# A pre-norm decoder block on one core: where the FFN's weights are loaded, cast and split in the last attention slots

## The chip, the core and the metric

One core of a Trainium2 chip runs the whole block in one launch. The metric is the device time of a run in microseconds (us). The engines are named as the profile names them: PE (TensorE), with its weight loads as PEld, DVE (VectorE), ACT (ScalarE), POOL (GpSimd) and SP (SyncE, which here only issues DMAs).

## What is computed

One decoder block on x (8 batches of 128 tokens, width 512), in float32:

```python
x = x + gelu(layernorm(x) @ (w1·w2 * sparse_mask) + b2)
x = x + attention(layernorm(x), ctx)       # 32 query heads, 8 key/value heads of 128, RoPE, then wo
h = layernorm(x)
gate = silu(h @ tile(w1q).T + 0.5 * h @ a1.T @ b1.T)
up   =      h @ tile(w3q).T + 0.5 * h @ a3.T @ b3.T
x = x + (gate*up) @ tile(w2q).T + 0.5 * (gate*up) @ a2.T @ b2.T
```

w1q and w3q are 1376 x 128 and w2q is 512 x 344; each is used four times side by side. The low-rank factors a and b have rank 2.

## The kernel before, in words

Products in float32 precision are made of three passes: each operand is cast to a high part (fp32r), the rest is a low part, and PE does high·high, low·high and high·low (the helper `three`, lines 258 to 260). So each weight needs a cast (ACT) and a subtraction for its low part (POOL).

**Attention** runs in 64 slots, one for each pair of key/value group and batch, and two slots more that drain the pipeline. In slot n PE makes the scores of slot n (line 521), projects queries or keys of later slots while there are any (up to slot 58), transposes the probabilities of slot n-1 (line 532), multiplies the attention output of slot n-2 by wo (`three`, 12 matmuls), and multiplies the probabilities of slot n-1 by the values. The order within a slot is written out by hand for each engine, and each engine works in order:
- ACT: `o_h` (line 792), the high part of the output of slot n-2; `pT_h` (764), the transposed probabilities of slot n-1; four exponentials (804).
- DVE: `o_l` (1046), `nmx` and the mask (1063), `pT_l` (1034), the reciprocal of the row sums (1082), the addition to the residual `xres` (1092). Slots 59 to 65 also have the third norm's statistics of one batch each, which end in `vep`, variance plus epsilon (920).
- POOL: `pr` (1258), the probabilities times the reciprocal, on which PE's next transposes wait; then weight splits, or RoPE's additions (1229).

**The last slots** (TAIL is 58, SLOTS is 64) prepare the FFN beside attention. The third norm of batch b goes in three steps: `vep` on DVE, the power -1/2 on POOL (`inverse_c`, 1274), and `norm_c` on ACT (749, 756), which writes `xn3`; PE transposes it a slot later (508), ACT copies it to `xc` (744). The FFN's weights lie over the memory of attention's operands (xT, wq, the stream's ring `stg`, cT), so their loads wait until those are done with. SP (lines 400 to 414) waits for the last projection, the last value product and the last chunk of the stream, and then issues `a_raw`, `g1_raw`, `g3_raw`, `bg_raw`, `bu_raw`, `a2c`, and a little later the three loads of the down weights. ACT casts (`weights_hi`, lines 766 to 784): w1q in slot 60 behind the exponentials, w3q in slot 61, the stack `bg` in 62 and `bu` in 63 ahead of the exponentials, and the down weights in slot 64. `norm_c` stands near the start of slots 60 to 65, ahead of `pT_h` and the exponentials. POOL does the power behind `pr` in each slot, the low parts of w1q and w3q in slots 61 and 62, those of the stacks in 63 and 64, and those of the down weights behind all slots.

**The FFN.** Behind slot 65 come 24 up tiles: two halves of 512 tokens, each with three rows of tiles t of four quarters j, tile i of a half having t = i//4 and j = i%4. For each, PE does eight matmuls into two banks (`up`; gate and up sides, and the two low-rank stacks, line 598), ACT a silu (832), DVE the product `gate` (1121), POOL the sum `gsum` over j (1331, for j = 1, 2, 3); DVE and ACT weigh the product for the low-rank sum (1134, 1138, 844), and POOL adds a part of it (`add_second`, 1319). PE's tile i+2 waits for the product of tile i. Behind each four tiles ACT casts the sum (`split_gs`, 854) and DVE takes its low part (1144). In ACT's program that cast stands behind the silu of tiles 4, 8 and 12 (then 17, 20, 24), ahead of the silu of the next tile. The down product (`down_rows`, 258 to 260, and `down_lora`, 631) of the first four batches stands behind up tile 17, that of the others at the end. DVE adds the residual and SP stores.

Of the kernel before, what the change touches and what calls it, by code (L numbers as in the profile page):

```python
# [21 lines left out]
P = 128  # L22
# [6 lines left out]
FF = 1376  # L29
# [58 lines left out]
def decoder_block(nc, stream, x, mask, consts, spmask, b2, w1q, w3q, w2q, a_cols, bg_rows, bu_rows,  # L88
                  a2_cols, b2_rows, out):
    with ExitStack() as ctx:  # L90
        def sem(name):
            return ctx.enter_context(nc.semaphore(name))

        def sb(scope, name, shape, dt=F32):
            return scope.enter_context(nc.sbuf_tensor(name, shape, dt))
# [80 lines left out]
        g3_l = sb(r1, "g3_l", [P, FF], F32R)  # L176
        g1_raw = sb(r1, "g1_raw", [P, FF])
        g3_raw = sb(r1, "g3_raw", [P, FF])
# [5 lines left out]
        r2 = ExitStack()  # L184
        bg_raw = sb(r2, "bg_raw", [STK, FF])
        bu_raw = sb(r2, "bu_raw", [STK, FF])
# [53 lines left out]
        womm, accd = sem("womm"), sem("accd")  # L240
        in_ff = [sem(f"in_ff{i}") for i in range(4)]
        g_hi, g_lo, shifted = sem("g_hi"), sem("g_lo"), sem("shifted")
# [19 lines left out]
        def f(ap):  # L262

            return ap.bitcast(F32)
# [102 lines left out]
        def _(sp):  # L367
# [30 lines left out]


            sp.wait_ge(tile_mm, TE * 2 * KV)  # L400
            sp.wait_ge(vmm, SLOTS // 2)
            sp.wait_ge(chunk_lo, NCH - CH_A)
            sp.dma_start(a_raw[:], a_cols.rearrange("(k p) c -> p k c", p=P)).then_inc(in_ff[0], 16)
            sp.dma_start(g1_raw[:], w1q).then_inc(in_ff[0], 16)
            sp.dma_start(g3_raw[:], w3q).then_inc(in_ff[0], 16)
            sp.dma_start(bg_raw[:], bg_rows).then_inc(in_ff[1], 16)
# [18 lines left out]
        def _(pe):  # L425
# [144 lines left out]
            def lora_in(hf):  # L570
                pe.wait_ge(in_ff[0], 3 * 16)
                pe.wait_ge(t3_out, 4 * hf + 4)
                for k in range(KC):
                    mm = pe.matmul(ps[0:STK, 3 + hf, :], a_raw[:, k, :], xc[:, k, :], start=(k == 0),
                                   stop=(k == KC - 1))
                mm.then_inc(umm, 1)
# [35 lines left out]
            def down_rows(b, t):  # L612

                if t == 0:
                    if b == 0:
                        pe.wait_ge(g2_lo, 1)
                    if 2 <= b < 6:
                        pe.wait_ge(outd, b - 1)
                    if b >= 6:
                        pe.wait_ge(gated, 2 * UPS - 1)  # L620
                pe.wait_ge(gs_lod, FT * (b // 4) + t + 1)
                rows = min(P, FQ - t * P)
                cols = slice((b % 4) * S, (b % 4 + 1) * S)
                three(pe, ps[:, down_bank[b], :], gs_h[0:rows, t, cols], gs_l[0:rows, t, cols],
                      g2_h[0:rows, t, :], g2_l[0:rows, t, :], t == 0, False)
# [53 lines left out]
        def _(act):  # L679
# [85 lines left out]

            def weights_hi(n):

                if n == TAIL + 2:
                    act.wait_ge(in_ff[0], 3 * 16)
                    act.copy(g1_h[:], g1_raw[:]).then_inc(g_hi, 1)  # L770
                if n == TAIL + 3:
                    act.copy(g3_h[:], g3_raw[:]).then_inc(g_hi, 1)
                if n == TAIL + 4:
                    act.wait_ge(in_ff[1], 2 * 16)
                    act.copy(bg_s[:], bg_raw[:]).then_inc(bs_hi, 1)
                if n == TAIL + 5:
                    act.copy(bu_s[:], bu_raw[:]).then_inc(bs_hi, 1)
                if n == SLOTS:
                    act.wait_ge(womm, SLOTS - B)
                    act.wait_ge(in_ff[2], 3 * 16)  # L780
                    act.copy(bd_s[:], bd_raw[:]).then_inc(bd_hi, 1)
                    act.copy(g2_h[:, 0:FT - 1, :], g2_raw[:, 0:FT - 1, :])
                    act.copy(g2_h[0:FQ - (FT - 1) * P, FT - 1, :], g2_raw[0:FQ - (FT - 1) * P, FT - 1, :])\
                       .then_inc(g2_hi, 1)

            def slot(n, turn=None):
# [6 lines left out]
                if TAIL + 3 <= n <= SLOTS:  # L793
                    split_c(n - TAIL - 3)
                if n >= TAIL + 2:
                    norm_c(n - TAIL - 2)
                if 1 <= n <= SLOTS:
                    split_p(n - 1, turn)
                if n >= TAIL + 3:
                    weights_hi(n)  # L800
                if n < SLOTS:
# [5 lines left out]
                    last.then_inc(expd, 1)  # L807
                if n == TAIL + 2:
                    weights_hi(n)
                for c in chunks_of(n):  # L810
# [65 lines left out]
            split_sum(0)  # L876
            split_c(4)
            load_table(ACT.Silu)
            act.wait_ge(in_ff[3], 16)
            for i in range(2 * UPS):  # L880
                silu(i)
                if i < 2:
                    norm_c(6 + i)
                if not alone(i):
# [9 lines left out]
                if i == 7:  # L894
                    split_sum(1)
                if i == UPS + 4:
                    split_v(0)
# [312 lines left out]
        def _(pool):  # L1210
# [66 lines left out]
            def stack_lo(stk, raw, src, count, done):  # L1277
# [4 lines left out]
                pool.wait_ge(done, 1)  # L1282

            for n in tail_slots:
                slot(n)
                if n >= TAIL + 1:
                    inverse_c(n - TAIL - 1)
                if TAIL + 3 <= n <= TAIL + 4:

                    i = n - TAIL - 3  # L1290
                    hi, lo, raw = ((g1_h, g1_l, g1_raw), (g3_h, g3_l, g3_raw))[i]
                    pool.wait_ge(g_hi, i + 1)
                    for piece in range(2):
                        cols = slice(piece * FF // 2, (piece + 1) * FF // 2)
                        pool.tensor_tensor(lo[:, cols], raw[:, cols], f(hi[:, cols]), ALU.subtract)\
                            .then_inc(g_lo, 1)
                if n == TAIL + 5:
                    pool.wait_ge(powd, B // 2 + B + n - TAIL)
                    stack_lo(bg_s, bg_raw, bs_hi, 1, bg_lod)
                if n == SLOTS:  # L1300
                    pool.wait_ge(powd, B // 2 + B + n - TAIL)
                    stack_lo(bu_s, bu_raw, bs_hi, 2, bu_lod)
            inverse_c(B - 1)
            pool.wait_ge(womm, SLOTS)
            pool.wait_ge(g2_hi, 1)
            pool.tensor_tensor(g2_l[:, 0:FT - 1, :], g2_raw[:, 0:FT - 1, :],
                               f(g2_h[:, 0:FT - 1, :]), ALU.subtract)
            r = FQ - (FT - 1) * P
            pool.tensor_tensor(g2_l[0:r, FT - 1, :], g2_raw[0:r, FT - 1, :],
                               f(g2_h[0:r, FT - 1, :]), ALU.subtract).then_inc(g2_lo, 1)  # L1310
            pool.wait_ge(g2_lo, 1)
            stack_lo(bd_s, bd_raw, bd_hi, 1, bd_lo)

# [9 lines left out]
            for i in range(2 * UPS):  # L1323
# [9 lines left out]
                if not alone(i) and i % UPS != 1 and i != LATE:  # L1333
                    add_second(i)
            add_second(LATE)

# [83 lines left out]
```

## Time and profile before

| | |
|---|---|
| time, median of 3 runs | 723.83 us (723.80 to 723.88) |
| time of the profiled execution | 723.44 us |
| its span, first to last instruction | 721.7 us |
| mean granted TensorE clock | 0.999 |
| busy share of the span | PE 97%, PEld 81%, DVE 68%, ACT 43%, POOL 49% |

Matmuls overlap, so PE's busy share is high even where it does not work at its best; where PE waits is read from the waits, and from the starts of its instructions. In a timeline row the first number is the start in us from the span's start and the second the duration; the bracket tells how long the engine stood idle ahead of it and who ended that.

### The profile page before, as it was taken

To read this page: it belongs to the slowest core of one execution; us is meant where nothing else is said; L and a number is where in the kernel's file an instruction comes from. 1 tells how busy PE (TensorE), PEld (TensorE's weight loads), DVE (VectorE), ACT (ScalarE), POOL (GpSimd) and SP (SyncE) were. 2 spreads that over 40 slices of the span, in tenths; PEclk is the share of its full clock that TensorE was granted. 3 is DMA by queue.
4 is the path that set the end of the run, shared out by engine and by line. 5 is a ranking of instruction groups with operands and counts; after the bars stand their busy time and mean duration, and the time that the engine had idled before them with its cause. 6 is when DMAs were issued, how large, how long until landed. Compare 5 with 4: busy or idle time off the path is not lost. (4 is left out here: it accounts for less than half of the span.)

```text
span 721.7 us, 11824 instructions
## 1 busy us (share of the span) xinstructions
PE 701.8 (97%) x3634; PEld 583.6 (81%) x3634; DVE 491.2 (68%) x1294; ACT 308.9 (43%) x917; POOL 353.5 (49%) x300
## 2 busy tenths in 40 slices
PE   8689999999999999999999999999999999999997
PEld 7577888888888888888888888888888887766675
DVE  6977766666666566667666666676666567679956
ACT  5642334343544342434343434343444335975431
POOL 1698534353546243536452425464434243577633
PEclk9999999999999999999999999999999999999999
DMA  8523111111111010101110111021101007000011
GB/s 302 177 87 89 45 31 30 31 44 30 45 45 44 30 29 30 44 29 44 44 53 21 29 30 44 29 52 47 48 16 30 1 1 199 1 1 1 0 59 58
DMA packets 19774, 35.50 MB, mean 49 GB/s; under 512 B 2651, under 2 KB 3931, under 8 KB 19731
## 3 DMA queue, kind: packets, MB, share of 16 engines
q1 hardware_dynamic: 19731, 35.01, 16.2%
q8 instruction: 17, 0.28, 0.2%
q14 instruction: 26, 0.21, 0.1%
HBM read 32.91 MB, written 2.10 MB: 49 GB/s over the span
## 5 line engine op out<-in xcount | busy, mean ns | idle before, releaser
L1258 POOL TENSOR_TENSOR pr<-pr,rc 128x512 f32<-128x512 f32 x64 | 66.6, 1041 | 293.9 <-DVE rc L1082 293.9
L764 ACT CAST pT_h<-ps 128x512 fp32r<-128x512 f32 x64 | 37.5, 585 | 240.9 <-PE ps L532 240.9
L1034 DVE TENSOR_TENSOR pT_l<-ps,pT_h 128x512 fp32r<-128x512 f32 x64 | 44.2, 691 | 104.7 <-ACT pT_h L764 104.6
L258 PE MATMUL ps<-wo_h,o_h 128*128 128x512 f32 x256 | 106.5, 416 | 1.2 <-DVE o_l L1046 1.0
L1229 POOL TENSOR_TENSOR qr<-qr,rot 128x512 f32<-128x512 f32 x80 | 102.6, 1290 | 9.9 <-DVE rot L988 9.9
L258 PE MATMUL ps<-xT_h,wq_h 128*128 128x512 f32 x256 | 104.1, 407 | 0.8 <-DVE rot L988 0.7
L804 ACT ACTIVATE pr<-pr,nmx 128x128 f32<-128x128 f32 x256 | 99.8, 393 | 11.8 <-DVE nmx L1063 11.8
L260 PE MATMUL ps<-xT_h,wq_l 128*128 128x512 f32 x256 | 100.4, 392 | 0.0
L260 PE MATMUL ps<-wo_h,o_l 128*128 128x512 f32 x256 | 100.2, 391 | 0.0
L259 PE MATMUL ps<-wo_l,o_h 128*128 128x512 f32 x256 | 100.2, 391 | 0.0
L259 PE MATMUL ps<-xT_l,wq_h 128*128 128x512 f32 x256 | 99.7, 389 | 0.0
L521 PEld LDWEIGHTS ps<-qr 128*128 128x128 f32 x512 | 66.9, 191 | 5.2
L521 PE MATMUL ps<-qr 128*128 128x128 f32 x512 | 67.4, 274 | 0.0
L985 DVE TENSOR_TENSOR qr<-ps,cst 128x512 f32<-128x512 f32 x80 | 55.3, 691 | 14.2 <-PE ps L260 13.1
L1063 DVE CUSTOM_DVE_ANT_0 pr<-ps,maskq 128x128 f32<-128x128 f32 x256 | 58.6, 285 | 2.9 <-issue 2.9
L258 PEld LDWEIGHTS ps<-wo_h,o_h 128*128 128x128 f32 x256 | 48.2, 188 | 11.3 <-DVE o_l L1046 2.6
L260 PEld LDWEIGHTS ps<-wo_h,o_l 128*128 128x128 f32 x256 | 48.0, 188 | 11.1
L260 PEld LDWEIGHTS ps<-xT_h,wq_l 128*128 128x128 f32 x256 | 48.0, 188 | 10.5
L258 PEld LDWEIGHTS ps<-xT_h,wq_h 128*128 128x128 f32 x256 | 48.2, 188 | 10.0 <-issue 1.8
L987 DVE TENSOR_TENSOR rot<-ps,cst 64x512 f32<-64x512 f32 x80 | 55.4, 693 | 1.1
L988 DVE TENSOR_TENSOR rot<-ps,cst 64x512 f32<-64x512 f32 x80 | 54.7, 684 | 1.1
L259 PEld LDWEIGHTS ps<-xT_l,wq_h 128*128 128x128 f32 x256 | 48.3, 189 | 8.5
(156 smaller groups left out, 1514.1 us busy)
## 6 DMA issues: line engine op xcount, KB each, us to landing
stg<-in_stream SPq DMA_DIRECT2D x96, 256.0 KB, 2.7
xres<-in_x SPq DMA_DIRECT2D x8, 256.0 KB, 7.2
out<-ost SPq DMA_DIRECT2D x7, 256.0 KB, 2.0
spm<-in_spmask SPq DMA_DIRECT2D x1, 1024.0 KB, 8.2
g_raw<-in_w1q SPq DMA_DIRECT2D x1, 688.0 KB, 4.6
g_raw<-in_w3q SPq DMA_DIRECT2D x1, 688.0 KB, 7.8
bg_raw<-in_bg_rows SPq DMA_DIRECT2D x1, 516.0 KB, 8.7
bu_raw<-in_bu_rows SPq DMA_DIRECT2D x1, 516.0 KB, 11.2
```

The source lines that it names most:

```text
L258: pe.matmul(dst, a_hi, b_hi, start=first, stop=False)
L259: pe.matmul(dst, a_hi, b_lo, start=False, stop=False)
L260: return pe.matmul(dst, a_lo, b_hi, start=False, stop=last)
L521: mm = pe.matmul(scores[:, n % 2, h, :], qr[:, n // 4 % 2, 1 + h, cols], qr[:, n // 4 % 2, 0, cols], start=True, stop=True)
L804: last = act.activation(pr[:, n % 2, h, :], pr[:, n % 2, h, :], ACT.Exp, bias=nmx[:, n % 2, h:h + 1], scale=-1.0, accum_out=rs[:, n % 2, h ...
L985: dve.tensor_tensor(qr[:, half % 2, e, :].rearrange("p (b s) -> p b s", b=4), src, table(0, DK, cosT), ALU.mult)
L987: dve.tensor_tensor(dst[0:h], src[h:DK], table(h, DK, sinT), ALU.mult)
L988: dve.tensor_tensor(dst[h:DK], src[0:h], table(0, h, sinT), ALU.mult).then_inc(rope_mul, 1)
L1034: dve.tensor_tensor(pT_l[:], ps[:, 4, :], f(pT_h[:]), ALU.subtract).then_inc(pT_lod, 1)
L1063: last = dve.tensor_tensor_reduce(pr[:, n % 2, h, :], scores[:, n % 2, h, :], maskq[:, b, :], -1.0, HIGHEST, ALU.add, ALU.min, nmx[:, n % ...
L1229: pool.tensor_tensor(qr[:, half % 2, e, :], qr[:, half % 2, e, :], rot[:, t % 2, :], ALU.add)\
L1258: pool.tensor_tensor(pr[:, n % 2], pr[:, n % 2], rc[:, n % 2, :].rearrange("p (h a) -> p h a", a=1) .to_broadcast([P, HG, P]), ALU.mult).t ...
```

## The change

- SP loads `g1_raw` (w1q) as soon as the last chunk of the stream has been split, to a place over the stream's ring; `bg_raw` takes its old place. Behind the wait for the last projection come `g3_raw`, `a_raw`, `bg_raw`, `bu_raw`, `a2c`.
- ACT casts w1q in slot 58 behind the exponentials and w3q in slot 59 ahead of them. The stacks are cast in halves, ahead of the exponentials of slots 60 to 63. The casts of the down weights go behind the silus of up tiles 8, 9 and 10. `norm_c` of batch b goes from the start of slot 60+b to the end of slot 59+b; batch 6 comes ahead of the table load for silu and batch 7 behind the silu of tile 0.
- POOL does the power ahead of `pr`. The low parts of w1q and w3q follow slots 58 and 59, those of the stacks slots 62 and 64. The low parts of the down weights go behind the additions of up tiles 9, 10 and 11, one row of tiles each, and that of their low-rank stack behind tile 13.

```diff
@@ -174,7 +174,7 @@
-        g1_raw = sb(r1, "g1_raw", [P, FF])
+        bg_raw = sb(r1, "bg_raw", [STK, FF])
...
         r2 = ExitStack()
-        bg_raw = sb(r2, "bg_raw", [STK, FF])
+        g1_raw = sb(r2, "g1_raw", [P, FF])
...
@@ -397,12 +397,12 @@
                     load_chunk(4 * RING + r, turn, stream[bass.ds(place, 1)].rearrange("a p n -> (a p) n"))
...
+            sp.wait_ge(chunk_lo, NCH - CH_A)
+            sp.dma_start(g1_raw[:], w1q).then_inc(in_g1, 16)
             sp.wait_ge(tile_mm, TE * 2 * KV)
             sp.wait_ge(vmm, SLOTS // 2)
-            sp.wait_ge(chunk_lo, NCH - CH_A)
+            sp.dma_start(g3_raw[:], w3q).then_inc(in_ff[0], 16)
             sp.dma_start(a_raw[:], a_cols.rearrange("(k p) c -> p k c", p=P)).then_inc(in_ff[0], 16)
-            sp.dma_start(g1_raw[:], w1q).then_inc(in_ff[0], 16)
-            sp.dma_start(g3_raw[:], w3q).then_inc(in_ff[0], 16)
             sp.dma_start(bg_raw[:], bg_rows).then_inc(in_ff[1], 16)
             sp.dma_start(bu_raw[:], bu_rows).then_inc(in_ff[1], 16)
             sp.dma_start(a2c[:], a2_cols).then_inc(in_ff[3], 16)
@@ -568,7 +568,7 @@
...
             def lora_in(hf):
-                pe.wait_ge(in_ff[0], 3 * 16)
+                pe.wait_ge(in_ff[0], 2 * 16)
                 pe.wait_ge(t3_out, 4 * hf + 4)
                 for k in range(KC):
                     mm = pe.matmul(ps[0:STK, 3 + hf, :], a_raw[:, k, :], xc[:, k, :], start=(k == 0),
@@ -613,7 +613,7 @@
 
                 if t == 0:
                     if b == 0:
-                        pe.wait_ge(g2_lo, 1)
+                        pe.wait_ge(g2_lo, FT)
                     if 2 <= b < 6:
                         pe.wait_ge(outd, b - 1)
                     if b >= 6:
@@ -763,25 +763,34 @@
                     act.wait_ge(pv, at(m, BODY, turn))
                 act.copy(pT_h[:], ps[:, 4, :]).then_inc(pT_hid, 1)
 
-            def weights_hi(n):
-
-                if n == TAIL + 2:
-                    act.wait_ge(in_ff[0], 3 * 16)
-                    act.copy(g1_h[:], g1_raw[:]).then_inc(g_hi, 1)
-                if n == TAIL + 3:
-                    act.copy(g3_h[:], g3_raw[:]).then_inc(g_hi, 1)
-                if n == TAIL + 4:
-                    act.wait_ge(in_ff[1], 2 * 16)
-                    act.copy(bg_s[:], bg_raw[:]).then_inc(bs_hi, 1)
-                if n == TAIL + 5:
-                    act.copy(bu_s[:], bu_raw[:]).then_inc(bs_hi, 1)
-                if n == SLOTS:
+            def gate_up_hi(i):
+
+                if i == 0:
+                    act.wait_ge(in_g1, 16)
+                    act.wait_ge(tile_mm, TE * 2 * KV)
+                else:
+                    act.wait_ge(in_ff[0], 2 * 16)
+                hi, raw = ((g1_h, g1_raw), (g3_h, g3_raw))[i]
+                act.copy(hi[:], raw[:]).then_inc(g_hi, 1)
+
+            def stack_hi(i):
+
+                act.wait_ge(in_ff[1], 2 * 16)
+                stk, raw = ((bg_s, bg_raw), (bu_s, bu_raw))[i // 2]
+                cols = slice(i % 2 * FF // 2, (i % 2 + 1) * FF // 2)
+                act.copy(stk[:, cols], raw[:, cols]).then_inc(bs_hi, 1)
+
+            def down_hi(i):
+
+                if i == 0:
                     act.wait_ge(womm, SLOTS - B)
                     act.wait_ge(in_ff[2], 3 * 16)
+                    act.copy(g2_h[:, 0:FT - 1, :], g2_raw[:, 0:FT - 1, :]).then_inc(g2_hi, 1)
+                elif i == 1:
+                    rows = FQ - (FT - 1) * P
+                    act.copy(g2_h[0:rows, FT - 1, :], g2_raw[0:rows, FT - 1, :]).then_inc(g2_hi, 1)
+                else:
                     act.copy(bd_s[:], bd_raw[:]).then_inc(bd_hi, 1)
-                    act.copy(g2_h[:, 0:FT - 1, :], g2_raw[:, 0:FT - 1, :])
-                    act.copy(g2_h[0:FQ - (FT - 1) * P, FT - 1, :], g2_raw[0:FQ - (FT - 1) * P, FT - 1, :])\
-                       .then_inc(g2_hi, 1)
 
             def slot(n, turn=None):
                 if n >= 2:
@@ -792,12 +801,12 @@
                     act.copy(o_h[:], ps[:, 5, :]).then_inc(o_hid, 1)
                 if TAIL + 3 <= n <= SLOTS:
                     split_c(n - TAIL - 3)
-                if n >= TAIL + 2:
-                    norm_c(n - TAIL - 2)
                 if 1 <= n <= SLOTS:
                     split_p(n - 1, turn)
-                if n >= TAIL + 3:
-                    weights_hi(n)
+                if n == TAIL + 1:
+                    gate_up_hi(1)
+                if TAIL + 2 <= n < TAIL + 6:
+                    stack_hi(n - TAIL - 2)
                 if n < SLOTS:
                     act.wait_ge(masked, at(n + 1, BODY, turn))
                     for h in range(HG):
@@ -805,8 +814,10 @@
                                               bias=nmx[:, n % 2, h:h + 1], scale=-1.0,
                                               accum_out=rs[:, n % 2, h:h + 1])
                     last.then_inc(expd, 1)
-                if n == TAIL + 2:
-                    weights_hi(n)
+                if n == TAIL:
+                    gate_up_hi(0)
+                if TAIL + 1 <= n <= SLOTS:
+                    norm_c(n - TAIL - 1)
                 for c in chunks_of(n):
                     chunk(c, turn)
                 if makes_values(n):
@@ -875,12 +886,13 @@
                 slot(n)
             split_sum(0)
             split_c(4)
+            norm_c(6)
             load_table(ACT.Silu)
             act.wait_ge(in_ff[3], 16)
             for i in range(2 * UPS):
                 silu(i)
-                if i < 2:
-                    norm_c(6 + i)
+                if i == 0:
+                    norm_c(7)
                 if not alone(i):
                     weigh(i)
                 if i == UPS:
@@ -893,6 +905,8 @@
                     split_c(7)
                 if i == 7:
                     split_sum(1)
+                if 8 <= i < 11:
+                    down_hi(i - 8)
                 if i == UPS + 4:
                     split_v(0)
                 if i == UPS + 5:
@@ -1281,35 +1295,36 @@
                     .then_inc(done, 1)
                 pool.wait_ge(done, 1)
 
+            def gate_up_lo(i):
+
+                hi, lo, raw = ((g1_h, g1_l, g1_raw), (g3_h, g3_l, g3_raw))[i]
+                pool.wait_ge(g_hi, i + 1)
+                for piece in range(2):
+                    cols = slice(piece * FF // 2, (piece + 1) * FF // 2)
+                    pool.tensor_tensor(lo[:, cols], raw[:, cols], f(hi[:, cols]), ALU.subtract)\
+                        .then_inc(g_lo, 1)
+
+            def down_lo(t):
+
+                rows = min(P, FQ - t * P)
+                pool.wait_ge(g2_hi, t // (FT - 1) + 1)
+                pool.tensor_tensor(g2_l[0:rows, t, :], g2_raw[0:rows, t, :], f(g2_h[0:rows, t, :]),
+                                   ALU.subtract).then_inc(g2_lo, 1)
+
             for n in tail_slots:
-                slot(n)
                 if n >= TAIL + 1:
                     inverse_c(n - TAIL - 1)
-                if TAIL + 3 <= n <= TAIL + 4:
-
-                    i = n - TAIL - 3
-                    hi, lo, raw = ((g1_h, g1_l, g1_raw), (g3_h, g3_l, g3_raw))[i]
-                    pool.wait_ge(g_hi, i + 1)
-                    for piece in range(2):
-                        cols = slice(piece * FF // 2, (piece + 1) * FF // 2)
-                        pool.tensor_tensor(lo[:, cols], raw[:, cols], f(hi[:, cols]), ALU.subtract)\
-                            .then_inc(g_lo, 1)
-                if n == TAIL + 5:
-                    pool.wait_ge(powd, B // 2 + B + n - TAIL)
-                    stack_lo(bg_s, bg_raw, bs_hi, 1, bg_lod)
+                slot(n)
+                if TAIL <= n < TAIL + 2:
+                    gate_up_lo(n - TAIL)
+                if n == TAIL + 4:
+                    pool.wait_ge(normd, n + 1)
+                    stack_lo(bg_s, bg_raw, bs_hi, 2, bg_lod)
                 if n == SLOTS:
                     pool.wait_ge(powd, B // 2 + B + n - TAIL)
-                    stack_lo(bu_s, bu_raw, bs_hi, 2, bu_lod)
+                    stack_lo(bu_s, bu_raw, bs_hi, 4, bu_lod)
             inverse_c(B - 1)
             pool.wait_ge(womm, SLOTS)
-            pool.wait_ge(g2_hi, 1)
-            pool.tensor_tensor(g2_l[:, 0:FT - 1, :], g2_raw[:, 0:FT - 1, :],
-                               f(g2_h[:, 0:FT - 1, :]), ALU.subtract)
-            r = FQ - (FT - 1) * P
-            pool.tensor_tensor(g2_l[0:r, FT - 1, :], g2_raw[0:r, FT - 1, :],
-                               f(g2_h[0:r, FT - 1, :]), ALU.subtract).then_inc(g2_lo, 1)
-            pool.wait_ge(g2_lo, 1)
-            stack_lo(bd_s, bd_raw, bd_hi, 1, bd_lo)
 
             def add_second(i):
                 hf, t, j, rows = up_of(i)
@@ -1332,6 +1347,11 @@
                                        ALU.add).then_inc(gsd, 1)
                 if not alone(i) and i % UPS != 1 and i != LATE:
                     add_second(i)
+                if 9 <= i < 9 + FT:
+                    down_lo(i - 9)
+                if i == 13:
+                    pool.wait_ge(gsd, 3 * (i // 4) + 1)
+                    stack_lo(bd_s, bd_raw, bd_hi, 1, bd_lo)
             add_second(LATE)
...
```

## Rows read from the trace of the kernel before

**Rows 1.** Waits of PE, stretch 480 to 722 us: who waited, total us, times, longest.
```profile
PE ps L532 <- POOL pr L1258: 2.3, 3, 1.5
```

**Rows 2.** PE's timeline, slots 60, 61 and 64: start, duration, what, idle before and releaser.
```profile
608.94 0.50 PE L258 MATMUL ps<-wo_h,o_h 128*128 128x512 f32 x1
...
614.50 0.50 PE L258 MATMUL ps<-wo_h,o_h 128*128 128x512 f32 x1
...
633.12 0.50 PE L258 MATMUL ps<-wo_h,o_h 128*128 128x512 f32 x1
```

**Rows 3.** POOL's timeline, slots 58 to 62.
```profile
602.53 1.26 POOL L1229 TENSOR_TENSOR qr<-qr,rot 128x512 f32<-128x512 f32 x1 [0.98 <-DVE rot L988]
...
618.81 1.04 POOL L1258 TENSOR_TENSOR pr<-pr,rc 128x512 f32<-128x512 f32 x1 [5.54 <-DVE rc L1082]
619.81 0.55 POOL L1274 TENSOR_TENSOR rstd<-vep,cst 128x1 f32<-128x1 f32 x1
620.33 3.31 POOL L1295 TENSOR_TENSOR g_l<-g_raw,g_h 128x688 fp32r<-128x688 f32 x2
625.09 1.04 POOL L1258 TENSOR_TENSOR pr<-pr,rc 128x512 f32<-128x512 f32 x1 [1.45 <-DVE rc L1082]
```

**Rows 4.** ACT's timeline, slots 60 and 62.
```profile
607.58 0.58 ACT L792 CAST o_h<-ps 128x512 fp32r<-128x512 f32 x1 [1.28 <-PE ps L260]
...
620.39 0.29 ACT L749 ACTIVATE shift<-nmean,rstd 128x1 f32<-128x1 f32 x1 [0.58 <-POOL rstd L1274]
620.72 0.82 ACT L756 ACTIVATE xn<-xres,shift,rstd 128x512 f32<-128x512 f32 x1
621.44 0.56 ACT L764 CAST pT_h<-ps 128x512 fp32r<-128x512 f32 x1
621.91 1.34 ACT L775 CAST bg_s<-bg_raw 96x1376 fp32r<-96x1376 f32 x1
```

**Rows 5.** DVE's timeline, slots 59 and 60.
```profile
603.09 0.68 DVE L1046 TENSOR_TENSOR o_l<-ps,o_h 128x512 fp32r<-128x512 f32 x1
...
606.13 0.14 DVE L920 TENSOR_SCALAR vep<-mv 128x1 f32<-128x1 f32 x1
...
608.19 0.69 DVE L1046 TENSOR_TENSOR o_l<-ps,o_h 128x512 fp32r<-128x512 f32 x1 [0.61 <-ACT o_h L792]
```

**Rows 6.** DMA issues: tile, queue, count, size each, median us from issue to landing.
```profile
g_raw<-in_w1q SPq DMA_DIRECT2D x1, 688.0 KB, 4.6
```

**Rows 7.** SP's timeline: when the first FFN load is issued.
```profile
597.63 0.39 SPq L403 DMA_DIRECT2D a_raw<-in_a_cols  x1
```

**Rows 8.** DVE's timeline in the up stage: tiles 3, 9 and 17.
```profile
652.60 0.69 DVE L1121 TENSOR_TENSOR gate<-ps,sil 128x512 f32<-128x512 f32 x1 [0.65 <-POOL gsum L1331]
...
669.59 0.68 DVE L1144 TENSOR_TENSOR gs_l<-gsum,gs_h 128x512 fp32r<-128x512 f32 x1
...
686.43 0.69 DVE L1121 TENSOR_TENSOR gate<-ps,sil 128x512 f32<-128x512 f32 x1 [1.19 <-ACT sil L832]
```

**Rows 9.** ACT's timeline in the up stage: tile 9, and ahead of tile 13.
```profile
667.05 0.59 ACT L832 ACTIVATE sil<-ps 88x512 f32<-88x512 f32 x1 [0.74 <-PE ps L598]
...
675.66 0.62 ACT L854 CAST gs_h<-gsum 88x512 fp32r<-88x512 f32 x1
```

**Rows 10.** POOL's timeline in the up stage: tiles 9 to 11, and 13 to 15.
```profile
669.76 1.66 POOL L1331 TENSOR_TENSOR gsum<-gsum,gate 88x512 f32<-88x512 f32 x1 [3.82 <-DVE ps L1138]
...
672.63 2.72 POOL L1331 TENSOR_TENSOR gsum<-gsum,gate 88x512 f32<-88x512 f32 x2
678.89 4.51 POOL L1331 TENSOR_TENSOR gsum<-gsum,gate 128x512 f32<-128x512 f32 x3 [3.54 <-DVE ps L1134]
```

**Rows 11.** PE's timeline in the up stage: the start of tile 15.
```profile
677.55 0.50 PE L258 MATMUL ps<-xs_h,g_h 128*128 128x512 f32 x1 [0.71 <-DVE gate L1121]
```

**Rows 12.** Stretches: length, busy us (instructions) of PE, PEld, DVE, ACT, POOL; PEclk; DMA share; GB/s.
```profile
19.20:22.20 3.00, 0.00 (x0) 0.00 (x0) 3.00 (x6) 2.71 (x5) 0.00 (x0) 1.00 1.11 347
22.20:25.00 2.80, 2.79 (x12) 2.34 (x13) 2.80 (x5) 1.91 (x4) 1.30 (x2) 1.00 0.40 148
```

More of the change, by code:

```diff
@@ L240, in decoder_block @@
         womm, accd = sem("womm"), sem("accd")
-        in_ff = [sem(f"in_ff{i}") for i in range(4)]
+        in_g1, in_ff = sem("in_g1"), [sem(f"in_ff{i}") for i in range(4)]
         g_hi, g_lo, shifted = sem("g_hi"), sem("g_lo"), sem("shifted")
```

## The prediction

> **What bounds the kernel now.** I read the page's busy shares, then PE's waits over the last 240 us, then the timelines of the five engines there. PE sets the time nearly everywhere; its longest wait in the last slots is for POOL's scaling of the probabilities, 2.3 us in three waits [rows 1]. PE's wo product starts at 608.94, 614.50 and 633.12 in slots 60, 61 and 64 [rows 2]: one period of 5.56, then three that take 18.62 together. The cause is a ring of work that returns to itself once a slot. From the scaling at 618.81 POOL goes to the power (1.00 later), ACT to the norm's shift (0.58), `xn3` (0.33), `pT_h` (0.72) and the stack's cast (0.47), and from the cast's start it takes 3.18 over exponentials and reciprocal to the scaling at 625.09: 6.28 in all [rows 3, 4]. Later, in the up stage, PE waits for DVE's product ahead of tile 15 [rows 11].
>
> **The tail without the ring.** The power now goes ahead of the scaling, and `norm_c` goes behind the exponentials. The power, the norm and half of each stack's cast leave the path from transposes to scaling. What is late next is a second ring, from one `o_h` to the next: to `o_l` 0.61 [rows 4, 5], from `o_l` to `vep` 3.04 as in slot 59 [rows 5], then a hand-over, then power to shift 0.58, shift to `xn3` 0.33, `xn3` to ACT's next instruction 0.72 [rows 3, 4]. That is 5.28 without the hand-over. DVE starts 0.03 after ACT's `o_h` ends [rows 4, 5], and `vep` lasts 0.14, so the hand-over is near 0.2; with up to 0.3 the ring is 5.5 to 5.6, about PE's own 5.56. I take 5.58. From the wo product of slot 60 to that of slot 64 it was 24.18 [rows 2], and 4 x 5.58 is 22.32: **-1.86**. If ACT's order, which has hardly any slack left, costs 0.1 more a slot, it is -1.46; below 5.56 a slot PE can't go, so -1.94 is the other end.
>
> **The early casts.** w1q is loaded earlier and cast behind slot 58's exponentials, where ACT was idle 1.28 ahead of its next work in the like place of slot 60 [rows 4]; the cast of the same width takes 1.34 [rows 4]. Without that cover it would cost 1.3. w3q and `a_raw` now have to land for slot 59. They are issued at about 597.6 as before [rows 7]; they are the bytes that were ahead of w1q's landing, 4.6 after its issue [rows 6], so I take 602.7. `xn3` can't start before the power, so even 1 us of lateness on ACT there would hide behind POOL (next part). The stacks land earlier than before, since one load has left their queue. These edits go in at zero, bounds 0 and 1.3.
>
> **POOL in slot 59.** w1q's two subtractions stand behind slot 58 on POOL, with the power of batch 0 and the scaling of slot 59 queued behind them. They start when RoPE's last addition ends, at 602.53 + 1.26, and take 3.31 [rows 3]: the power starts near 607.05, though `vep` is ready at 606.27 [rows 5]. The shift follows at 607.63, `xn3` at 607.96, and ACT is free at 608.68. But ACT's order now has `o_h` of slot 60 behind that norm, and it started at 607.58 [rows 4]. `o_l` and PE's wo product of slot 60 move with it: **+1.10**. The scaling itself ends near 608.7, which alone would cost PE about 0.45; `o_h` ends later. Bounds: 0.5, if POOL's subtractions run faster here, and 1.6. w3q's subtractions end near 611.9, before the next `vep`, and those of `bg` (slot 62) and `bu` (slot 64) fit between two powers.
>
> **The start of the up stage.** The low parts of the down weights stood ahead of POOL's first sums; DVE waited 0.65 for one at tile 3 [rows 8]. PE has two tiles of lead, so part of this was hidden: bounds 0 and -0.65, I take **-0.2**, nearer to nothing since PE's wait for a product that the rows show stands ten tiles further on [rows 11]. The norms of batches 6 and 7 and the table load lie in ACT's time before tile 0 and PE's transposes of them come behind tiles 3 and 5: zero, bounds 0 and 0.3.
>
> **ACT's casts at tiles 8 to 10.** The widest has 1024 columns; by the 1.34 for 1376 columns it takes 1.0 [rows 4]. ACT was idle 0.74 ahead of silu 9 [rows 9], so that silu comes 0.1 to 0.3 late. PE's tile 12 waits for product 10, so bounds are 0 and 0.3; I take **+0.1**.
>
> **POOL at tiles 9 to 13.** This is where the price is. POOL was idle 3.82 ahead of its sum of tile 9 [rows 10], but the subtractions come behind that sum and cannot use this. Order now: sum 9, part 9, subtraction, sum 10, subtraction, sum 11, subtraction. ACT's cast `gs_h` of this row waits for sum 11, and silu 13 is queued behind it on ACT; silu 13 releases product 13, which releases PE's tile 15. Before, sum 11 ended at 672.63 + 2.72 = 675.35 [rows 10] and the cast started at 675.66 [rows 9]: 0.31 of slack. Two subtractions of 512 columns add 2 x 1.25 (RoPE's addition of 512 took 1.26, and 688 columns took 3.31/2, which scales to 1.23 [rows 3]). Sums 10 and 11 no longer wait for each other, 2.72 against 2 x 1.28, which gives back 0.15. Net 2.50 - 0.31 - 0.15 = **+2.05** on PE's tile 15, and it stays, since the chain from product 13 to tile 16 is as long as before. Bounds: 1.2, if the sums start earlier against PE than before, and 3.7 (second rival). The third subtraction falls into the 3.54 that POOL waits ahead of sum 13; that of the stack (1.3 at most) makes sum 15 late, which ended at 683.40 [rows 10], while product 17, which needs it, started at 686.43, and then for silu's sake [rows 8]: zero, with 3 us of cover.
>
> **The sum.** -1.86 + 1.10 - 0.2 + 0.1 + 2.05 = +1.19. The profiled execution took 723.44, so 724.63 against itself; it lies 0.39 below the median of 723.83, which gives **725.0**. About 0.2%, or 1.45 us, is what a measurement of this kernel can tell from no change.
>
> **Rivals.** (1) POOL's subtractions at tiles 9 to 11 hide: if sum 9 comes so much earlier that ACT's cast waits no longer than before, the term of 2.05 goes and 723.83 - 0.86 = 723.0 is left. For it speaks POOL's idle time of 3.82 and 3.54 there [rows 10]; against it that program order puts the work behind sum 9, which waits for DVE's weighing, tied to PE's tile 9.
>
> (2) Slower: POOL's four operations between part 9 and sum 11 are stretched. Sum 9 took 1.66 where 1.26 is usual, while DVE's `gs_l` at 669.59 ran beside it [rows 3, 8, 10]. Four times 0.40 is 1.6: +2.8, 726.6. It decides where DVE takes two operands from SBUF in this stretch. Of DVE's work there only `gs_l` does, at its start; products and weighing read PSUM, and sums 10 and 11 took 2.72 beside them. The Trainium skill's "GPSIMD Engine Reference", section "Key points", says that POOL shares its SBUF interfaces with DVE and is slowed by DVE instructions with two SBUF inputs. Sum 9's 1.66 agrees with that; by this rule the four would stay at their usual length here.
>
> (3) PE's clock falls in the wait ahead of tile 15, which would grow to about 2.7 us. Twelve matmuls take 2.79 at a granted clock of 1.00 [rows 12]; a tile of eight takes 1.9, and twice that at the level of 1.2 GHz. One such tile makes +3.1, 726.9. Against it: PE stood still for the whole 3.00 us from 19.2 to 22.2 and the granted clock stayed at 1.00, which is 2.4 GHz, then and after [rows 12]. The Trainium skill's "TensorE: Matmul & The Clock Gate", section "HAM oscillation — how this bites in real kernels", says that idle gaps of PE let the clock fall. By that rule alone such a wait is a risk; the row shows a longer one without it.
>
> (4) The last slots keep their 6.28: another ring, through ACT's order, takes the place of the first. Then -1.86 falls away: +3.05, 726.9. The sum of 5.5 to 5.6 speaks against it.
>
> (5) Neither price is paid, neither in slot 60 nor at tile 15: -1.96, 721.9. This would need POOL to finish both lots of subtractions in its idle time, which program order forbids twice.
>
> **How the numbers follow.** The forecast has 0.60, with a range of its own of +0.5 to +1.9 from the bounds above; a third of it (0.19) lies over 1.45. Rival 1 has 0.13, rival 2 0.12, rival 3 0.04, rival 4 0.05, rival 5 0.06. Slower: 0.19 + 0.12 + 0.04 + 0.05 = 0.40. Faster is rival 5 alone, 0.06. The rest, 0.54, is within 0.2%. The range goes from 722.9, which takes in rival 1, to 726.6, rival 2; rivals 3 to 5, 0.15 together, are left out.
>
> **What the profile after would show.** Right: periods of 5.5 to 5.6 between wo products from slot 61 on; `o_h` of slot 60 behind `xn3`, about 1.1 late against slot 59; no wait of PE for the scaling from slot 61 on; one new wait of PE ahead of tile 15, 2.5 to 3 us long, with ACT's `gs_h` released by POOL's sum just before. Wrong: `o_h` of slot 60 released by PE; the wait ahead of tile 15 still under 1 us; ACT idle for a DMA in slot 59; a granted clock below 1.00 behind tile 15.

## The result, and the profile after

The changed kernel takes 727.06 us (median of 4 runs, 725.77 to 727.82) against 723.82 for the kernel before in the same comparison; the ratio is 1.0045, 95% interval 1.0031 to 1.0058. It is slower, and the time lies above the range that was given. The profiled execution took 725.77 us, with a span of 723.7. It reached the wo product of slot 58 0.61 earlier than the profiled execution of before (597.19 against 597.80). That difference is there before anything that was changed, so the stretches below are compared by differences within a run.

PE's waits from 480 us on, in the changed kernel (us in total, times, longest), show where PE stands still now. The scaling by POOL has nearly left the list [rows 1]; DVE's product `gate` is now first, with one wait of 2.7:

```profile
PE ps L258 <- DVE gate L1135: 3.4, 3, 2.7
PE ps L258 <- DVE o_l L1060: 2.4, 3, 1.0
PE ps L532 <- POOL pr L1272: 0.2, 1, 0.2
```

PE's timeline gives the starts of the wo products of slots 60, 61 and 64; these answer to [rows 2]:

```profile
609.41 0.50 PE L258 MATMUL ps<-wo_h,o_h 128*128 128x512 f32 x1 [0.71 <-DVE o_l L1060]
...
614.97 0.50 PE L258 MATMUL ps<-wo_h,o_h 128*128 128x512 f32 x1
...
631.66 0.50 PE L258 MATMUL ps<-wo_h,o_h 128*128 128x512 f32 x1 [0.71 <-DVE o_l L1060]
```

From slot 60 to slot 64 it is 22.25 now, 24.18 before: -1.93. Slot 60 itself is late. POOL's and ACT's timelines show why; the power waits behind the two subtractions, the shift behind the power, and `o_h` behind the norm:

```profile
603.15 3.32 POOL L1304 TENSOR_TENSOR g_l<-g_raw,g_h 128x688 fp32r<-128x688 f32 x2
606.43 0.55 POOL L1288 TENSOR_TENSOR rstd<-vep,cst 128x1 f32<-128x1 f32 x1
```

```profile
607.01 0.29 ACT L749 ACTIVATE shift<-nmean,rstd 128x1 f32<-128x1 f32 x1 [1.32 <-POOL rstd L1288]
607.34 0.81 ACT L756 ACTIVATE xn<-xres,shift,rstd 128x512 f32<-128x512 f32 x1
608.06 0.57 ACT L801 CAST o_h<-ps 128x512 fp32r<-128x512 f32 x1
```

Where `o_h` was released by PE [rows 4], it now starts 0.72 after `xn3` does, with no idle time between: it was ready and stood in line.

At the start of the up stage ACT's timeline has a stall that was not forecast. Between silu 0 and silu 1 the norm of batch 7 waits 1.37 for PE:

```profile
643.96 0.60 ACT L843 ACTIVATE sil<-ps 128x512 f32<-128x512 f32 x1 [1.05 <-PE ps L598]
644.60 0.29 ACT L749 ACTIVATE shift<-nmean,rstd 128x1 f32<-128x1 f32 x1
646.27 0.82 ACT L756 ACTIVATE xn<-xres,shift,rstd 128x512 f32<-128x512 f32 x1 [1.37 <-PE ps L508]
646.99 0.57 ACT L843 ACTIVATE sil<-ps 128x512 f32<-128x512 f32 x1
```

L508 is PE's transpose of batch 5. `xn3` has two buffers, batch 7 takes that of batch 5, and batch 5 is transposed behind up tile 1.

At tiles 9 to 13, POOL's timeline shows the subtractions (L1311) between the sums (L1346), and ACT's that `gs_h` waits for the last of them; compare [rows 9, 10]:

```profile
669.02 1.66 POOL L1346 TENSOR_TENSOR gsum<-gsum,gate 88x512 f32<-88x512 f32 x1 [4.08 <-DVE ps L1152]
670.64 1.29 POOL L1334 TENSOR_TENSOR lsec<-lsec,prod 88x512 f32<-88x512 f32 x1
671.88 1.30 POOL L1311 TENSOR_TENSOR g_l<-g_raw,g_h 128x512 fp32r<-128x512 f32 x1
673.13 1.31 POOL L1346 TENSOR_TENSOR gsum<-gsum,gate 88x512 f32<-88x512 f32 x1
674.38 1.31 POOL L1311 TENSOR_TENSOR g_l<-g_raw,g_h 128x512 fp32r<-128x512 f32 x1
675.64 1.29 POOL L1346 TENSOR_TENSOR gsum<-gsum,gate 88x512 f32<-88x512 f32 x1
```

```profile
674.45 0.59 ACT L871 COPY lora<-ps 128x512 f32<-128x512 f32 x1 [1.42 <-DVE ps L1152]
676.96 0.62 ACT L865 CAST gs_h<-gsum 88x512 fp32r<-88x512 f32 x1 [1.93 <-POOL gsum L1346]
677.49 0.59 ACT L843 ACTIVATE sil<-ps 128x512 f32<-128x512 f32 x1
```

Silu 13 at 677.49 gives product 13, and that gives PE's tile 15, which starts after 2.72 of idle time ([rows 11] had 0.71):

```profile
678.85 0.79 PE L258 MATMUL ps<-xs_h,g_h 128*128 128x512 f32 x1 [2.72 <-DVE gate L1135]
```

Then the clock. The stretches of the same profile (length, then busy us and instructions of PE, PEld, DVE, ACT and POOL, granted clock, DMA share, GB/s) have a granted clock of 0.50, TensorE's level of 1.2 GHz, for 3.4 us from just before tile 15 starts:

```profile
675.00:678.50 3.50, 1.13 (x5) 0.57 (x3) 1.16 (x3) 1.15 (x3) 3.15 (x3) 1.00 0.00 0
678.50:681.90 3.40, 3.05 (x7) 2.47 (x8) 3.40 (x6) 1.21 (x2) 1.64 (x1) 0.50 0.01 2
```

### The profile page after: what moved, and what is told of

Read it like the earlier page. It is cut to its first block, busy times and chain, and to the rows that moved or that the text cites. A ratio compares the mean times of both kernels' runs of the same rounds, so it can differ in the third digit from the quotient of the medians.

```text
span 723.7 us, 11827 instructions
## 1 busy us (share of the span) xinstructions
PE 705.2 (97%) x3634; PEld 586.7 (81%) x3634; DVE 489.9 (68%) x1294; ACT 309.4 (43%) x919; POOL 353.8 (49%) x301
## 4 chain that ended last, share of the span: by engine, by line
PE 90%; DVE 4%; ACT 2%; issue 2%; POOL 2%; DMA 0%; DVEq 0%; ACTq 0%; POOLq 0%
PE ps L258 26%; PE ps L260 25%; PE ps L259 25%; PE ps L521 7%; PE ps L532 4%; PE ps L598 1%; PE ps L574 1%; PE ps L447 1%; POOL gsum L1346 1%; DVE xn L938 1%; PE ps L508 1%; DVE o_l L1060 0%; PE ps L608 0%; POOL g_l L1304 0%; ACT o_h L801 0%
## 5 line engine op out<-in xcount | busy, mean ns | idle before, releaser
L1060 DVE TENSOR_TENSOR o_l<-ps,o_h 128x512 fp32r<-128x512 f32 x64 | 43.9, 687 | 16.9 <-PE ps L521 6.3
```

## The experiments

Eight kernels ran, in two sessions of four, each beside the kernel before on one chip. In the first session (c1 to c4) the kernel before took 723.94 (27 runs), in the second 723.66 (32 runs). Every ratio is to the kernel before in the same session.

**c1_fill: work for PE in the wait.**

```diff
                 up(i)
+                if i == UPS + 2:
+                    for _ in range(10):
+                        pe.matmul(ps[:, 4, :], g1_h[:, 0:P], xs_h[:, 0:HALF], start=True, stop=True)
```

> The changed kernel with ten matmuls of 128x512 put in PE's program behind up tile 14, into a PSUM bank that is free there; their result is used by nobody. Theory (the wait of 2.7 us ahead of tile 15 is what lets the clock fall): PE has work in the wait, the granted clock stays at 1.00 from 675 to 690 us, tile 15 starts no later, and the time falls by 1 to 2 us against the changed kernel, to 725 to 726, with less spread. Rival (the clock falls for something else, or its fall costs nothing): the low stretch stays or the time stays at 726 to 728.

It took 725.64 (11 runs), ratio 1.0025 (1.0016 to 1.0035). In its profiled run PE's timeline has the ten matmuls (L659) ahead of tile 15, and the two stretches around the start of tile 15 keep a clock of 1.00, which is 2.4 GHz:

```profile
677.30 2.49 PE L659 MATMUL ps<-xs_h,g_h 128*128 128x512 f32 x10
680.22 0.50 PE L258 MATMUL ps<-xs_h,g_h 128*128 128x512 f32 x1 [0.43 <-DVE gate L1138]
...
682.72 0.50 PE L258 MATMUL ps<-xs_h,g_h 128*128 128x512 f32 x1 [0.36 <-DVE gate L1138]
```

```profile
676.00:680.00 4.00, 3.79 (x17) 2.73 (x15) 1.64 (x3) 1.49 (x3) 3.55 (x3) 1.00 0.00 0
680.00:683.50 3.50, 2.92 (x11) 2.10 (x12) 3.41 (x7) 1.80 (x3) 1.87 (x2) 1.00 0.01 2
```

Tile 15 starts 37.01 after tile 0, as in the changed kernel (37.00), so the filling made nothing later, and tile 16 follows after 2.50 in place of 3.36. Over whole runs the kernel is 1.70 over the kernel before, where the changed kernel was 3.24 over it, and 2.80 in a1_same below. The intervals of these overlap, and one profiled run at full clock proves little, since a1_same has one without the filling. The mean clocks say more: ten of the eleven runs here have 0.996 or more, of the changed kernel's thirteen (four in the result, nine in a1_same) only six. So the runs support the theory that work for PE in the wait keeps the clock up; they do not settle it.

**c2_down_early: POOL's subtractions ahead of the sums.**

```diff
-                if 9 <= i < 9 + FT:
-                    down_lo(i - 9)
+                if i == 8:
+                    down_lo(0)
+                    down_lo(1)
+                if i == 12:
+                    down_lo(2)
```

> The changed kernel with POOL's subtractions of the down weights moved ahead of the sums: two at tile 8, where POOL waits about 4 us, one at tile 12. Theory (two subtractions ahead of sum 11 delay gs_h, silu 13 and tile 15): the wait ahead of tile 15 falls from 2.7 to about 0.7 us, the clock stays at 1.00, and the time falls by 2.05 and the clock's share, to 723.3 to 724.3. Rival (the chain over DVE or ACT's casts would hold tile 15 back anyway): the wait stays over 2 us and the time over 725.5.

It took 723.95 (11 runs), ratio 1.0004 (0.9995 to 1.0013). PE's timeline shows the wait ahead of tile 15 back at 0.71, its size of before, and its granted clock stays at 1.00 there:

```profile
679.68 0.50 PE L258 MATMUL ps<-xs_h,g_h 128*128 128x512 f32 x1 [0.71 <-DVE gate L1135]
```

POOL's timeline has the two subtractions where it idled, and the sums of tiles 10 and 11 together again. The two subtractions took 3.00 together there, where two of 1.30 in the changed kernel make 2.60. No run shows why; they hid nevertheless:

```profile
668.83 3.00 POOL L1311 TENSOR_TENSOR g_l<-g_raw,g_h 128x512 fp32r<-128x512 f32 x2 [1.04 <-ACT g_h L788]
...
674.76 2.72 POOL L1346 TENSOR_TENSOR gsum<-gsum,gate 88x512 f32<-88x512 f32 x2
```

**c3_norm7: batch 7's norm behind silu 1.**

```diff
                 silu(i)
-                if i == 0:
+                if i == 1:
                     norm_c(7)
```

> The changed kernel with the norm of batch 7 behind silu 1, where it was before, instead of behind silu 0. Theory (xn3's buffer is free only when PE has transposed batch 5, behind tile 1, so silu 1 waits on ACT): the waits ahead of tiles 3 and 4 go, tile 6 starts about 0.8 earlier against slot 64, and since tile 15 hangs on tile 9 the end moves by as much: 0.6 to 0.9 less than the changed kernel, apart from its clock. Rival (tile 15 hangs on something that does not move with tile 9): tile 6 is earlier, tile 15 is not, 0.

Silu 1 no longer waits behind the norm: on ACT it now follows PE, and tile 6 starts 12.39 after tile 0, not 13.23. Tile 15 starts at 36.15, not 37.00, so it moved by 0.85 as well. PE's timeline has the starts of tiles 0 and 6, first of this run, then of the changed kernel's:

```profile
643.58 0.40 PE L258 MATMUL ps<-xs_h,g_h 128*128 128x512 f32 x1
...
655.97 0.48 PE L258 MATMUL ps<-xs_h,g_h 128*128 128x512 f32 x1
```

```profile
641.85 0.40 PE L258 MATMUL ps<-xs_h,g_h 128*128 128x512 f32 x1
...
655.08 0.48 PE L258 MATMUL ps<-xs_h,g_h 128*128 128x512 f32 x1
```

ACT's timeline of this run:

```profile
647.49 0.60 ACT L843 ACTIVATE sil<-ps 128x512 f32<-128x512 f32 x1 [1.21 <-PE ps L598]
647.99 0.28 ACT L749 ACTIVATE shift<-nmean,rstd 128x1 f32<-128x1 f32 x1
```

The whole run shows little of that: 726.75 (7 runs), ratio 1.0030 (1.0019 to 1.0042). In its profiled run the clock was at 0.50 for twice as long as in the changed kernel's:

```profile
679.00:682.40 3.40, 2.68 (x6) 2.15 (x7) 3.40 (x6) 1.21 (x2) 1.36 (x2) 0.50 0.01 2
682.40:685.80 3.40, 3.40 (x9) 2.64 (x8) 2.06 (x4) 1.32 (x2) 3.10 (x4) 0.50 0.00 0
```

By the median alone this experiment would say next to nothing; by the tiles it says that the 0.85 is real, and that the clock can take it back.

**c4_power: the low parts of w1q and w3q a slot later.**

```diff
-                if TAIL <= n < TAIL + 2:
-                    gate_up_lo(n - TAIL)
+                if TAIL + 1 <= n < TAIL + 3:
+                    gate_up_lo(n - TAIL - 1)
```

> The changed kernel with the low parts of w1q and w3q on POOL behind slots 59 and 60, not 58 and 59. Theory (w1q's low part holds up the power of batch 0, and o_h of slot 60 stands behind that norm on ACT): o_h of slot 60 is released by PE again, wo of slot 60 comes 1.1 earlier, later slots keep 5.6 each, and the time falls by 1.0 to 1.2 apart from the clock at tile 15. Rival (the price moves to the next power, of batch 1 or 2): wo of slot 61 or 62 is late by as much, 0.

It took 725.57 (9 runs), ratio 1.0023 (1.0013 to 1.0033). From wo of slot 59 to that of slot 60 it is 5.52, against 6.19 in the changed kernel and 5.12 before. So 0.67 came back, not the 1.1 that was expected, and no later slot paid for it. ACT's timeline shows the rest. The norm's wait for POOL is down to 0.64, but `o_h` still stands behind the norm, and is not released by PE:

```profile
607.60 0.30 ACT L749 ACTIVATE shift<-nmean,rstd 128x1 f32<-128x1 f32 x1 [0.64 <-POOL rstd L1288]
607.93 0.82 ACT L756 ACTIVATE xn<-xres,shift,rstd 128x512 f32<-128x512 f32 x1
608.65 0.57 ACT L801 CAST o_h<-ps 128x512 fp32r<-128x512 f32 x1
```

**b1_down_only: the down part alone, on the kernel before.** Its edit moves ACT's casts behind silus 8 to 10 and POOL's subtractions behind the sums of tiles 9 to 11 and 13, as in the change. Nothing else moves.

> The kernel before with one part of the change alone: the down weights cast by ACT behind silus 8 to 10 and split by POOL behind the sums of tiles 9 to 11 and 13. Theory (this part carries the loss): the last slots are as before, tile 3 loses its wait of 0.65 on DVE, the wait ahead of tile 15 grows from 0.7 to 2.7 us, the clock falls behind it in most runs, and the time is 2 to 4 us over the kernel before, 726 to 728. Rival (the loss comes from the last slots, or from both parts together): within 1 us of before.

It took 725.84 (12 runs), ratio 1.0029 (1.0015 to 1.0042). PE's waits have both the scaling's 2.3 of before and the new 2.7:

```profile
PE ps L258 <- DVE gate L1128: 3.1, 2, 2.7
PE ps L532 <- POOL pr L1265: 2.3, 3, 1.4
PE ps L258 <- DVE o_l L1053: 1.0, 1, 1.0
```

So this part alone makes the kernel slower by 2.2, at the low end of the 2 to 4 that were expected. It also has the gain at the start of the up stage: tile 6 starts 12.39 after tile 0, where before it was 12.56.

**a1_same: the changed kernel once more.**

> The changed kernel itself once more, beside the others of this call, for how often its clock falls. Theory (the wait of 2.7 us lets the clock fall in some runs for one stretch of 3.4 us, in others for two): its runs lie in groups 1 to 2 us apart by their mean clock, 725.5 to 728. Rival (the spread comes from the start of the kernel, as before's does): runs of one mean clock differ as much as runs of different ones.

It took 726.46 (9 runs), ratio 1.0034 (1.0021 to 1.0048). Five runs had a mean clock of 0.997 and took 725.08 to 726.66; four had 0.991 or 0.993 and took 726.20 to 727.66. The groups overlap, but the means are 725.93 and 727.15. In the profiled run the wait was there and the clock did not fall:

```profile
680.22 0.50 PE L258 MATMUL ps<-xs_h,g_h 128*128 128x512 f32 x1 [2.71 <-DVE gate L1135]
```

```profile
680.00:683.50 3.50, 2.91 (x11) 2.10 (x12) 3.41 (x7) 1.80 (x3) 1.86 (x2) 1.00 0.01 2
```

The same program with the same wait thus runs on at 2.4 GHz in one execution and falls to 1.2 in another. From the wo product of slot 58 to the start of up tile 23 this run took 108.36, as did c1_fill; the kernel before took 106.43, and the changed kernel's first profile 109.11. PE's timeline has these starts, first of a1_same, then of the kernel before:

```profile
598.56 0.48 PE L258 MATMUL ps<-wo_h,o_h 128*128 128x512 f32 x1
...
706.92 0.39 PE L258 MATMUL ps<-xs_h,g_h 128*88 128x512 f32 x1
```

```profile
597.80 0.48 PE L258 MATMUL ps<-wo_h,o_h 128*128 128x512 f32 x1
...
704.22 0.40 PE L258 MATMUL ps<-xs_h,g_h 128*88 128x512 f32 x1
```

**c5_all and c6_norm0: mended together.** c5_all has the edits of c2_down_early, c3_norm7 and c4_power. c6_norm0 also puts batch 0's norm behind `o_h`:

```diff
                     act.copy(o_h[:], ps[:, 5, :]).then_inc(o_hid, 1)
+                if n == TAIL + 2:
+                    norm_c(0)
...
-                if TAIL + 1 <= n <= SLOTS:
+                if TAIL + 2 <= n <= SLOTS:
                     norm_c(n - TAIL - 1)
```

> The changed kernel with three places mended together: POOL's subtractions at tiles 8 and 12, batch 7's norm behind silu 1, and the low parts of w1q and w3q behind slots 59 and 60. Theory (the three prices add up): 2.05 and the clock's 1.4, 0.8 and 0.7 less than the changed kernel, about 722, 1.8 under the kernel before. Rival (one wait takes the place of another): 723.5 to 724.

> The kernel with the three places mended, and batch 0's norm on ACT behind o_h of slot 60 instead of ahead of it. Theory (with POOL mended slot 60 still starts 0.4 late against before, since this o_h waits for the norm): another 0.4 less, about 721.6. Rival (pT_h and the exponentials behind it then come late): no change.

c5_all took 722.22 (12 runs), ratio 0.9976 (0.9966 to 0.9987); c6_norm0 took 721.68 (12 runs), ratio 0.9966 (0.9956 to 0.9976); 722 and 721.6 were expected. From slot 58's wo product to tile 23 they take 104.81 and 104.44, 1.62 and 1.99 less than before, and over whole runs they are 1.44 and 1.98 faster. Slot 60 follows slot 59 after 5.11 in c6_norm0, 5.51 in c5_all: the 0.4 is there. ACT's timeline of c6_norm0 has `o_h` released by PE again and the norm behind it:

```profile
608.16 0.59 ACT L801 CAST o_h<-ps 128x512 fp32r<-128x512 f32 x1 [1.26 <-PE ps L260]
608.64 0.30 ACT L749 ACTIVATE shift<-nmean,rstd 128x1 f32<-128x1 f32 x1
```

c6_norm0 is the changed kernel with four pieces of work in other places, and the same work in all.

## Why the prediction missed

All differences here are of starts in the profiled runs. a1_same's run, whose clock did not fall at tile 15, gives the sum without the clock: from slot 58's wo product to tile 23, 108.36 against 106.43 is +1.93, where +1.19 was forecast.

- **The tail without the ring:** right in mechanism and size, -1.93 for -1.86, and every period from slot 60 to 64 is 5.54 to 5.58. PE's timeline lists no wait from slot 61 to slot 63, so there PE's own work sets the period; the second ring, from one `o_h` to the next, does not.
- **POOL in slot 59:** right, +1.07 (6.19 for 5.12) against +1.10. c4_power and c6_norm0 split it: 0.67 are POOL's order, 0.4 ACT's. The 0.4 would have been paid with POOL free, since the norm cannot end before `o_h` is due.
- **The early casts** cost nothing, as forecast: w1q's cast ended in time for `o_h`, and no row of ACT waits for a DMA in slot 59.
- **The start of the up stage failed.** The gain of 0.2 came (tile 6 at 12.39 for 12.56 in c3_norm7 and b1_down_only), but the norm of batch 7, taken as zero with a bound of 0.3, cost 0.84 at tile 6 (13.23 for 12.39). The step weighed ACT's time, which it placed before tile 0 although batch 7's norm stands behind silu 0, and PE's transposes of these norms. It did not look at the buffer that `xn3` writes, whose last reader is PE behind tile 1. The moved work carried a wait with it, and silu 1 was queued behind that wait.
- **ACT's casts at tiles 8 to 10** cost 0.08 (tile 6 to tile 12: 15.20 for 15.12) against 0.1.
- **POOL at tiles 9 to 13:** right, +2.04 (tile 12 to tile 15: 8.57 for 6.53) against +2.05. b1_down_only shows that this part does it alone (8.57 there too). c2_down_early shows that its place in POOL's order is the cause and not the work: with the same subtractions at tiles 8 and 12 the stretch takes 6.53 again.
- **The clock failed, by its chance.** Rival 3 had 0.04 and a price of 3.1 over before, 726.9; the median came at 727.06. That the two agree so well is luck: the sum it stands on was 0.74 too small, and its price for the clock too large by about as much. It was set aside on one row: one execution in which PE stood still for 3.00 with the clock at full level [rows 12]. One row of one run can show that a fall is possible; it cannot show that it does not happen. The five profiled runs that have the wait of 2.7 show a fall there in four, in a1_same none; the profiled runs without the wait (before, c1_fill, c2_down_early, c5_all, c6_norm0) show none there. The Trainium skill's "TensorE: Matmul & The Clock Gate", section "HAM oscillation — how this bites in real kernels", says that idle gaps of PE let the clock fall. Four of the five traces with the wait of 2.7 agree; a1_same's does not.
- **The clock's price** was put at 1.9 for a tile at half speed. The low stretch did not cover the whole tile: from its first matmul to its last, tile 15 took 3.13 in the changed kernel's profile and 1.73 in a1_same's, 1.40 more. Tile 16 was going to wait for product 14 anyway, so 0.75 reached the end (109.11 against 108.36). From tile 15 to tile 23, c4_power and b1_down_only lost 0.69 and 0.70 against a1_same's 26.70. With the clock low for twice as long, in c3_norm7, it was about 2.05: 109.57 against 108.36 - 0.84. Over medians it is some 1.1, an estimate from two sessions with overlapping intervals: a1_same is 2.80 over before in its session, c1_fill 1.70 in its own.
- Rivals 1, 2, 4 and 5 did not occur: both prices were paid, in slot 60 and at tile 15, POOL's subtractions kept to 1.30, and the period of 6.28 was gone.

So the sum is -1.93 + 1.07 - 0.17 + 0.84 + 0.08 + 2.04 = +1.93, and some 1.1 of clock at the median; together 3.0, beside the 3.2 and 2.8 that were measured in two comparisons. Two steps of the prediction failed: batch 7's norm, put at zero, cost 0.84, and the clock, left out of the sum, cost about 1.1.

What remains open is in which executions the clock falls. Only a profiled run tells where its low stretch lies; the other runs give a mean clock, in which a fall near the start counts as well. Eight of the ten profiled runs have a low stretch there, all but those of the kernel before and of c6_norm0, and the kernel before has low means too (0.993 to 1.000).

## What to carry to other kernels

Work that is moved on an in-order engine takes its waits along, those for a free buffer too, and everything behind it in the new place inherits them: list what the moved instruction waits for before costing it at nothing. Idle time on an engine is of use only to work that stands ahead of the wait in its program; behind it, the same work is on the path. And a longer wait of PE can have a second price beside its length: the clock, which here fell in some runs and not in others, so judge it over several profiled runs.

## What was unexpected of the hardware

- A wait of PE of the same length (2.71 and 2.72) left the granted clock at 1.00 in one execution of the same program and took it to 0.50 for 3.4 us in another; in c3_norm7, which differs in the place of one norm on ACT, it was 0.50 for 6.8 us.
- The clock also falls near the start, where PE waits for the first transposed tiles, in executions where that wait is not even longer than before's 3.05, after which it did not fall; nor did it after c6_norm0's 3.48. So the length of the wait alone does not tell which runs fall. This stretch of the changed kernel's profile has 0.67 on the mean, after a wait of 2.16:

```profile
22.20:25.00 2.80, 2.80 (x10) 2.16 (x9) 2.80 (x6) 2.33 (x4) 1.74 (x2) 0.67 0.19 70
```
